# A mixture-of-experts kernel on one Trainium2 core: short tiles one place ahead, two whole tiles at the end, the last one's halves taken singly

## The diff under test

The short tiles come one place earlier (positions 24, 26, ..., 36 instead of 26, 28, ..., 38), and the order ends 37, 29, 38, 30, 31: two whole tiles. On TensorE the second products of tile position 37 now come before the first products of position 38. For both of the last two, the second products wait for `ve_lo` chunk by chunk; those of the last are made in four parts, its two blocks go to two different Y banks, and each block has its own evacuation and its own add. ScalarE makes the last tile's bias weights ahead of its gelu.

```diff
@@ -55,8 +55,9 @@
 PACE = 6
 
 
-MIX = NF + 1 - (NX - NF)
-TILE = list(range(MIX)) + [k for j in range(NX - NF) for k in ((NF + j, MIX + j) if j < NX - NF - 1 else (NF + j,))]
+MIX = 2 * NF - NX - 1
+TILE = list(range(MIX)) + [k for j in range(NX - NF) for k in (NF + j, MIX + j)] + [NF - 1]
+LAST = NX - 1
 
 SPREAD = {NP - 2: 49, NP - 1: 56}
 READ = MIX - (NX - MIX) - 1
@@ -71,6 +72,13 @@
 def cell(k, n):
 
     return slice(k * NX + TILE[n], k * NX + TILE[n] + 1)
+
+
+def parts(n):
+
+    if n == LAST:
+        return (0, range(6)), (1, range(3)), (0, range(6, 8)), (1, range(3, 8))
+    return tuple((j, range(8)) for j in range(blocks(n)))
 
 
 def upto(n):
@@ -204,6 +212,9 @@
 
         def rows_of(b):
             return xT16[:, b // 2, b % 2 * 1024:b % 2 * 1024 + 1024].rearrange("p (j n) -> p j n", j=2)
+
+        def result(n, j):
+            return Y[(n - j) % 2 if n == LAST else n % 2][:, j * D:(j + 1) * D]
 
         def bound(u):
             return {0: M, 1: Y[1], 3: Z}.get(u, U)[:, 0:P]
@@ -546,10 +557,10 @@
                 pool.tensor_tensor(w, w, b2f[:, 0:blocks(n), :], ALU.add).then_inc(q_b2, 1)
 
             def add_rows(n):
-                pool.wait_ge(v_yo, n + 1)
                 if n:
                     pool.wait_ge(d_add, 16 * upto(n))
                 for j in range(blocks(n)):
+                    pool.wait_ge(v_yo, n + 1 + (j if n == LAST else 0))
                     pool.indirect_dma_start(out_rows, bass.IndirectOffsetOnAxis(xgm[:, n % 6, j, 3:4].bitcast(I32), 0), yo_of(n)[:, j, :],
                                             None, bounds_check=B * S - 1, oob_is_err=False, compute_op=ALU.add).then_inc(d_add, 16)
 
@@ -700,14 +711,15 @@
                 if s == 30:
                     unit_high(3)
 
+            def params(n):
+                if n >= 3:
+                    act.wait_ge(v_yo, n - 2)
+                r = act.value_load(etab[0:1, cell(4, n)], min_val=0, max_val=NE - 1)
+                act.activation(prme[:, n % 3, 0:12], prmr[:, bass.ds(r, 1), 0:12].rearrange("p a n -> p (a n)"), ACT.Copy).then_inc(ae_prm, 1)
+                act.wait_ge(ae_prm, n + 1)
+
             def gelu_tile(n, c):
                 pr = prme[:, n % 3, :]
-                if c == 0:
-                    if n >= 3:
-                        act.wait_ge(v_yo, n - 2)
-                    r = act.value_load(etab[0:1, cell(4, n)], min_val=0, max_val=NE - 1)
-                    act.activation(pr[:, 0:12], prmr[:, bass.ds(r, 1), 0:12].rearrange("p a n -> p (a n)"), ACT.Copy).then_inc(ae_prm, 1)
-                    act.wait_ge(ae_prm, n + 1)
                 act.wait_ge(pe_h, 4 * n + c + 1)
                 if n:
                     act.wait_ge(ve_lo, 4 * (n - 1) + c + 1)
@@ -729,9 +741,12 @@
                     act.activation(b2f[:, j, :], b2s[:, :], ACT.Copy, scale=wsel[:, n % 4, 2, j:j + 1]).then_inc(ae_b2, 1)
 
             for n in range(NX):
+                params(n)
+                if n == LAST:
+                    first_bias(n)
                 for c in range(4):
                     gelu_tile(n, c)
-                    if c == 2:
+                    if c == 2 and n < LAST:
                         first_bias(n)
                     for u in late(n, c, 5):
                         unit_high(u)
@@ -1221,18 +1236,22 @@
                 dve.wait_ge(v_own, next(own))
 
             def evacuate(n):
-                dve.wait_ge(pe_y, n + 1)
                 dve.wait_ge(q_b2, upto(n + 1) + n + 1)
                 if n >= 2:
                     dve.wait_ge(d_add, 16 * upto(n - 1))
                 for j in range(blocks(n)):
-                    t = dve.scalar_tensor_tensor(yo_of(n)[:, j, :], Y[n % 2][:, j * D:(j + 1) * D], wsel[:, n % 4, 1, j:j + 1],
+                    if j == 0 or n == LAST:
+                        dve.wait_ge(pe_y, n + 1 + j)
+                    t = dve.scalar_tensor_tensor(yo_of(n)[:, j, :], result(n, j), wsel[:, n % 4, 1, j:j + 1],
                                                  b2w[:, n % 2, j, :], ALU.mult, ALU.add)
-                t.then_inc(v_yo, 1)
+                    if n == LAST or j == blocks(n) - 1:
+                        t.then_inc(v_yo, 1)
 
             for n in range(NX + 1):
                 if n < NX:
                     select(n)
+                    if n == LAST:
+                        evacuate(n - 1)
                     for c in range(4):
                         split_h(n, c)
                         for u in late(n, c, 6):
@@ -1244,7 +1263,7 @@
                         if n == 0 and c == 3:
                             shared_rows(B - 2)
                             shared_rows(B - 1)
-                if n >= 1:
+                if n >= 1 and n != LAST:
                     evacuate(n - 1)
 
         def tensor_program(pe):
@@ -1449,21 +1468,27 @@
                         unit_bound(u)
 
             def expert_gemm2(n, e):
-                pe.wait_ge(ve_lo, 4 * n + 4)
+                if n < LAST - 1:
+                    pe.wait_ge(ve_lo, 4 * n + 4)
                 if n >= 2:
                     pe.wait_ge(v_yo, n - 1)
                 else:
                     pe.wait_ge(v_acc, B - 1 + n)
                 w = blocks(n) * P
                 k = n - READ + MIX
-                for j in range(blocks(n)):
+                for j, chunks in parts(n):
                     if j and MIX <= k < NX:
                         slots[k] = read_slot(k)
-                    for c in range(8):
+                    for c in chunks:
+                        if n >= LAST - 1 and j == 0 and c % 2 == 0:
+                            pe.wait_ge(ve_lo, 4 * n + c // 2 + 1)
+                        if n == LAST and j == 1 and c == 0:
+                            pe.wait_ge(v_yo, n)
                         for i, (hx, h) in enumerate(((hh, 0), (hh, 1), (hl, 0))):
-                            m = pe.matmul(Y[n % 2][:, j * D:(j + 1) * D], hx[:, n % 2, c * w + j * P:c * w + (j + 1) * P],
+                            m = pe.matmul(result(n, j), hx[:, n % 2, c * w + j * P:c * w + (j + 1) * P],
                                           we[:, bass.ds(e + 4096 + h * 2048 + c * D, D)], start=c == 0 and i == 0, stop=c == 7 and i == 2)
-                m.then_inc(pe_y, 1)
+                    if c == 7 and (n == LAST or j == blocks(n) - 1):
+                        m.then_inc(pe_y, 1)
 
             for n in range(NX + 1):
                 if n < NX:
@@ -1473,13 +1498,15 @@
                         pe.wait_ge(v_low, ready)
                     elif n == DONE:
                         pe.wait_ge(v_low, NU)
+                    if n == LAST:
+                        expert_gemm2(n - 1, slots[n - 1])
                     expert_gemm1(n, slots[n])
                 if n + 1 < DONE:
                     ready = pe.value_load(etab[0:1, cell(3, n + 1)], min_val=4, max_val=2 * NE + 2)
                 if n == 0:
                     for j in range(4):
                         gemm2(NP - 1, j)
-                else:
+                elif n != LAST:
                     expert_gemm2(n - 1, slots[n - 1])
 
         block = ctx.enter_context(nc.Block())
```

## The computation

```python
# c: each sequence's own adapter (down 256->128, relu, up, residual) and layer norm of x
h = gelu(einsum('bsd,edi->bsei', c, ew1) + eb1)          # 8 experts, I = 1024
all_outputs = einsum('bsei,eid->bsed', h, ew2) + eb2
weights_E = (one_hot(top2) * normalised_probs).sum(2)    # top 2 of 8 by a softmax gate
moe_out = einsum('bse,bsed->bsd', weights_E, all_outputs)
return x + (c + mlp_shared(c) + moe_out)                 # x is 16 x 256 x 256
```

## The kernel as it stood

| | us |
|---|---|
| time, median of 3 runs | 634.6 (633.39 to 636.38) |
| the profiled execution's own time | 629.53 |
| its span | 627.5 |
| TensorE busy over the span | 595.6 (95%) |
| VectorE, GpSimd, ScalarE busy | 506.1, 408.3, 385.3 |
| last matmul (second products of the last, short tile) | 615.08 to 615.35 |
| last evacuation on VectorE | 615.39 to 615.87 |
| last whole tile's adds landed (DMA step of the chain of waits) | 616.34 to 620.12 |
| 48 first or 48 second products of a whole tile, on the chain of waits | 5.24 and 5.44 |
| DMA traffic while the last whole tile's adds land, and behind the last add | 44 to 138 GB/s, 1 GB/s |
| last instruction of the chain, GpSimd's add | ends 622.5 |

### One profiled run, no edit

One profiled execution on the slowest core, in us unless ns is written; L12 is line 12 of the kernel. 1 busy time (PEld: TensorE's weight loads), 2 busy tenths in 40 slices (PEclk: granted clock), 3 DMA queues, 4 the chain that ended last, 5 costly groups with the idle time before them and its releaser, 6 DMA issues.

```text
span 627.5 us, 16905 instructions
## 1 busy us (share of the span) xinstructions
PE 595.6 (95%) x5107; PEld 486.1 (77%) x5107; DVE 506.1 (81%) x1209; ACT 385.3 (61%) x660; POOL 408.3 (65%) x319
## 2 busy tenths in 40 slices
PE   5889899999989999999999999999999999999992
PEld 3656566666656678888888888888888899889981
DVE  4888969889877985898989898989896667778880
ACT  3486737766866764767676767676754435555550
POOL 3462786887887421486868686858688566666663
PEclk8899999999999999999999999999999999999997
DMA  8887576594244954666667556676634364443411
GB/s 288 288 203 174 121 217 184 145 233 116 61 131 133 327 137 163 148 111 157 119 126 139 134 127 128 130 135 129 95 58 68 53 68 67 67 60 47 61 19 17
DMA packets 116740, 81.31 MB, mean 130 GB/s; under 512 B 71090, under 2 KB 106162, under 8 KB 116658
## 3 DMA queue, kind: packets, MB, share of 16 engines
q1 hardware_dynamic: 100802, 60.64, 39.5%
q0 software_dynamic: 13296, 16.92, 15.3%
q10 hardware_dynamic: 2560, 2.69, 1.3%
HBM read 43.21 MB, written 24.42 MB: 108 GB/s over the span
## 4 chain that ended last, share of the span: by engine, by line
PE 67%; POOL 9%; DVE 8%; issue 7%; ACT 4%; DMA 3%; SPq 0%; POOLq 0%; ACTq 0%
PE H L1443 30%; PE Y L1464 29%; PE Y L1361 5%; POOL xs_rows L503 4%; PE H L1346 3%; POOL wreg L481 2%; POOL wreg L471 2%; DVE hl L1120 1%; POOL wreg L485 1%; ACT hf L650 1%; DMA wreg<-in_vecs 1%; DMA xs_rows<-wreg 1%; POOL wreg L476 1%; ACT hh L658 1%; DVE wreg L881 1%
## 5 line engine op out<-in xcount | busy, mean ns | idle before, releaser
L719 ACT ACTIVATE hf<-H,prme 128x256 f32<-128x256 f32 (+1 forms) x312 | 149.3, 543 | 98.2 <-issue 87.4
L1443 PE MATMUL H<-xT,wreg 128*128 128x256 f16 (+1 forms) x1872 | 193.9, 263 | 0.0
L1464 PE MATMUL Y<-wreg,hh 128*128 x1136 | 188.3, 273 | 0.2
L1443 PEld LDWEIGHTS H<-xT,wreg 128*128 x1872 | 169.3, 98 | 17.7
L1464 PE MATMUL Y<-wreg,hl 128*128 x568 | 155.0, 273 | 0.0
L1464 PEld LDWEIGHTS Y<-wreg,hh 128*128 128x128 f16 x1136 | 111.1, 98 | 14.3 <-issue 0.6
L1203 DVE SCALAR_TENSOR_TENSOR hl<-hf,prme,hh 128x512 f16<-128x512 f32 (+1 forms) x156 | 115.3, 739 | 5.5
L1201 DVE TENSOR_SCALAR hh<-hf,prme 128x512 f16<-128x512 f32 (+1 forms) x156 | 87.8, 563 | 33.5 <-ACT hf L719 31.4
L553 POOL DMA_INDIRECT out_y<-hl,xgm x38 | 69.6, 1832 | 64.4 <-DVE hl L1229 44.9
L542 POOL TENSOR_SCALAR b2w<-b2t,wsel 128x256 f32<-128x256 f32 x71 | 98.7, 1605 | 17.6 <-DVE wsel L1218 12.1
L1346 PE MATMUL H<-xT,wreg 128*128 128x512 f16 x384 | 90.6, 385 | 6.7 <-ACT hf L650 4.9
(11 more groups left out here) (209 smaller groups left out, 679.1 us busy)
## 6 DMA issues: line engine op xcount, KB each, us to landing
stage<-in_w SPq DMA_DIRECT2D x16, 1024.0 KB, 6.3
b2t<-in_b SPq DMA_DIRECT2D x39, 128.0 KB, 3.2
wreg<-in_wpack SPq DMA_DIRECT2D x16, 256.5 KB, 3.8
wreg<-in_xt SPq DMA_DIRECT2D x16, 256.0 KB, 5.0
wreg<-in_vecs SPq DMA_DIRECT2D x16, 256.0 KB, 4.4
out_y<-wreg SPq DMA_DIRECT2D x16, 256.0 KB, 3.1
wreg<-in_x SPq DMA_DIRECT2D x14, 256.0 KB, 4.1
xs_rows<-wreg SPq DMA_DIRECT2D x9, 260.0 KB, 5.7
```

Source lines behind the costliest of these rows:

```text
L719: act.activation(hf[:, c, half * w:(half + 1) * w], H[c][:, half * w:(half + 1) * w], ACT.Gelu_apprx_tanh, bias=pr[:, ch:ch + 1], scale=pr ...
L1443: m = pe.matmul(H[c][:, half * w:(half + 1) * w], we[:, bass.ds(e + h * 2048 + k * 1024 + col, P)], xp[:, a + k, 0:w], start=i == 0, stop= ...
L1464: m = pe.matmul(Y[n % 2][:, j * D:(j + 1) * D], hx[:, n % 2, c * w + j * P:c * w + (j + 1) * P], we[:, bass.ds(e + 4096 + h * 2048 + c * D ...
```

## A guess before measuring

TensorE was taken to bound the kernel to its last product, about 615.35; the last add ends at 618.8, 5.0 us behind it gives 623.8, plus 0.3: 3.4 us under 627.5. Forecast 631.2 us, range 629.5 to 633.2.

## Timing with the edit

Change in run time: -0.36%.

| | before | after |
|---|---|---|
| time, median of 20 runs | 634.75 us (633.01 to 637.01) | 632.56 us (630.73 to 635.26) |
| ratio | | 0.9964, 95% interval 0.9953 to 0.9975 |
| span of the profiled execution | 627.5 | 631.6 |
| first expert matmul starts | 229.7 | 236.0 |
| last matmul ends | 615.35 | 622.29 |

The kernel is faster by 2.2 us by the medians and 2.3 us by the ratio (0.36%, 0.25 to 0.47%), though the profiled execution of after is 4.1 us longer than that of before. The two spans can't be compared whole: the first stage, whose code is the same, handed over to the experts at 229.7 us in the one and at 236.0 in the other. In the seven traces of this study that start lies anywhere from 229.7 to 237.4.

A forecast was written before the change was run, and what follows sets the result against it.

The forecast's parts named there:

- TensorE stays the bound to the last product: In the mixed stretch TensorE is busy 19.95 of 20 us, so moving the short tiles one place ahead gains nothing there.
- The adds ahead of the last land before its first half is evacuated: At the kernel's end, adds of the tile ahead start at about 608 and 610 and land at 614; evacuation about 614.5.
- The last tile's second products wait 0.3 us for `hl`: On TensorE, the last tile's second products start right behind its first ones, with 0.3 us of waits charged.
- The first half is evacuated and its add issued while TensorE still works: First half evacuated at about 614.5, its add generated from 615.3, the second from 617.2 to 618.8; TensorE ends about 615.35.
- The span behind the last add: From the last add to the span's end: the same 5.0 us as before, plus perhaps 0.3 for rows that move.
- The sum: The span ends at 623.8, plus 0.3 for rows that move: 3.4 us less than the 627.5 of before.
- The time and the direction: Whole kernel: 631.2 us, range 629.5 to 633.2; slower had a chance of 0.03.
- The likeliest class: Whole kernel faster by over 0.5%, chance 0.54; within 0.5% had 0.43.
- The strongest way to the other side: GpSimd late: adds ahead land at 618 instead of 614, the last two queue, TensorE waits 1 us; 635 us.

## Afterwards

### Why the prediction was right in its mechanism and one us too high in its gain

The main cause of the measured gain (634.75 to 632.56 us, ratio 0.9964, interval 0.9953 to 0.9975, which is 2.3 us) is that the second products of the tile ahead of the last come before the first products of the last. The adds of that tile to the output are then generated earlier, and the last tile's adds, which have to wait for their landing, wait less or not at all. Before, the landing came 4.8 us behind the last matmul (620.12 and 615.35 us); after, the traffic of these adds was over by 619.0 us, 3.3 us ahead of the last matmul's end at 622.29. With a whole tile last, this pays only together with a second step, the last tile's two blocks of 128 rows (its halves) evacuated and added singly. With these second products put back and all else of the change kept, the kernel took 635.32 us (ratio to before 0.9999) and the wait for the landing was back in the chain, 3.68 us from an add's start to its landing, which came 2.2 us behind the last matmul. With them early and the old order kept (a whole tile and then a short one last), it took 631.89 us (ratio 0.9952), and the landing came 1.1 us behind the last matmul.

The prediction went step by step as follows.

- TensorE stays the bound to the last product, so the order of tiles gains nothing in the mixed stretch: right. TensorE was busy 20.00 of 20 us from 580 to 600 us, 19.95 before, and the kernel before with the new order alone took 634.83 us, ratio 1.0005 (0.9989 to 1.0021).
- The adds ahead of the last land before its first half is evacuated: right. Their generation ended at 617.04 us and their traffic by 619.0; with the 2.2 us that a landing took behind generation before, an estimate of the landing is 619.2, ahead of the evacuation at 620.80 us, and nothing waited for it. Counted from the start of the last tile's second products (616.88 us; in the prediction 610.11, 5.24 us ahead of its last product at 615.35), they started 1.3 us sooner than estimated, 0.8 of it since weighing the bias took 3.7 us and not 4.5.
- The last tile's second products wait 0.3 us for `hl`: a wait this small did come, at about half the size. The matmul that had to wait started 0.27 us behind the one ahead of it, where the others follow at 0.11: 0.16 us.
- The first half is evacuated and its add issued while TensorE still works: right to 0.1 us. From the start of those second products the prediction had the two adds at 5.2 and 7.1 us and the end of the second at 8.7; they came at 5.24, 7.10 and 8.65. With the halves taken together the kernel took 635.11 us and its tail, from the last matmul to the end, was 11.34 us instead of 9.31: with a whole tile last, all of the gain hangs on this step as well. Taken together, the halves also cost waits for `hl`: the last tile's second products took 0.8 us over the 5.24 of 48 matmuls without a wait, and 0.2 in the changed kernel.
- The span behind the last add: this is the term that was mis-sized. The prediction took the 5.0 us of before and 0.3 for rows that move, 5.3 together; it measured 6.07. Where the last tile was short and moved almost nothing (1 GB/s behind the last add before), 5.0 us stood there in both traces; where the last add moved rows, 6.04 to 6.08 in four traces; and with the last block's rows dropped 4.97. So the rows that move cost 1.1 us, not 0.3.
- The sum: 3.4 us less than before was forecast, and the trace's terms give 3.4 - 0.8 = 2.6. From the first expert matmul on the two traces differ by 2.2; the 0.4 left is near the 0.47 us that TensorE idled early in the second stage in this execution after (238 to 300 us), and not in that of before. Such idle time came and went among the seven traces, 0 in four of them and 0.34 to 0.47 in three, and the kernel before with the new order alone had it too, while three kernels that shared the new order and one or both of the other parts with the changed one had none; so it is not charged to the change.

The rows behind that point, of after and before, with TensorE's busy time first:

```profile
238.00:300.00 62.00, 61.53 (x567) 54.92 (x565) 49.00 (x99) 39.81 (x74) 29.39 (x21) 1.00 0.57 134
```

```profile
238.00:300.00 62.00, 62.00 (x573) 55.57 (x571) 52.17 (x109) 42.82 (x77) 33.52 (x24) 1.00 0.60 137
```

- The time and the direction: 631.2 us was forecast, 632.56 measured, inside the range of 629.5 to 633.2. The likeliest class, faster by over 0.5% at 0.54, did not come out; the gain of 0.36% lies in the class within 0.5%, which had 0.43. Of the 1.1 us missing, 0.8 is the mis-sized term; the other 0.3 is within the interval of the ratio, which holds gains of 1.6 to 3.0 us.
- The strongest way to the other side, GpSimd late with the adds ahead of the last, so that they land some 2.6 us behind the last product (618 and 615.35) and the time is 635 us: it did not happen. The kernel with the second products put back shows what it costs: these adds landed 2.2 us behind the last matmul, and the time was 635.32 us. There GpSimd stood idle for 5.49 us ahead of these adds, waiting for VectorE's evacuation: the late second products made them late, and not GpSimd.

How the steps of the change hang together: with a whole tile last, both other parts are needed. The order alone is worth nothing (1.0005), the order with halves but without the early second products nothing (0.9999), the order with early second products but without halves nothing (0.9998), and all three 0.9964. The early second products in the old order come to 0.9952; its interval, 0.9935 to 0.9969, overlaps that of the three together, so neither is shown to be the better. So the new order is not what gains. By itself it brings the landing of the adds ahead 2.7 us nearer to the last matmul (4.8 to 2.1 us behind it), but puts a second add, 1.86 us, and rows that move, 1.1 us, at the very end. Once the early second products have made the landing early anyway, only that price is left, and the halves pay it back. Two parts of the change stayed in place wherever the second products were early and were not measured singly: the waits for `ve_lo` chunk by chunk, and the last tile's bias weights made on ScalarE ahead of its gelu. GpSimd weighs that bias ahead of the adds of the tile before, so the early adds should need them, but that is argued from the code. In the kernel with the second products put back both were present, and nothing was gained.

On the price of a landing: the second add of a whole tile took 3.78 us from its start to its landing before, 1.56 of it generation, so 2.2 us behind the generation. The Trainium skill, page "DMA: Bandwidth & Descriptors", section "Anatomy of one DMA — SWDGE (gpsimd) path", fits a DMA from GpSimd as 2.0 us and its bytes over 436e3 per us, most of the 2 us being completion; an estimate by it for 128 rows of 1 KB is 2.3 us. The trace agrees only if the page's time is counted from the end of generation; counted from the add's start it measured 3.78 us, 1.5 more than the estimate. The same page, section "Two DMAs through the same engine are not ordered", says that a DMA that depends on an earlier one has to be issued behind that one's completion; that is the wait that the kernel has between tiles, and no run here took it away.

### What to carry to other kernels

At the end of a kernel, work out the row of steps behind the last product and ask which of them wait for the tile ahead: an engine can be busy 100% to the end and the kernel still gain by giving it the same work in another order, so that the tile ahead is through with its transfers. The parts of this change were not additive; measuring each alone, or undoing it alone, told which one pays, and that a simpler change is not shown to gain less (0.9952 against 0.9964, intervals overlapping). Compare traces from a mark behind the stage that varies (here the first expert matmul), not by their spans: by their spans this gain would have read as a loss of 4 us.

### What the runs showed of the hardware

- The end of the span came 4.1 to 4.2 us behind the last DMA traffic in the three kernels looked at for it, and the traffic of an indirect add to the output ended 1.9 us behind its generation when its rows moved, and 0.8 to 0.9 when hardly any did. Traffic, generation and span end at 623.4, 622.50 and 627.5 in the kernel before, at 627.4, 625.53 and 631.6 after, and at 627.35, 626.53 and 631.5 with the last block's rows dropped.
- Two adds behind each other on GpSimd start 1.86 to 1.92 us apart although GpSimd's next vector work is seen to start about 1.1 us behind the start of an add: after the add at 607.98 the bias weighing starts at 609.07, inside the add's 1.60 us. GpSimd's spans are rough.
- The first stage took 229.7 to 237.4 us to the first expert matmul in seven executions. What makes it vary was not looked into.
